# Layer 3's sum: one of eight one-hot tiles moves from VectorE to ScalarE

### What does this kernel compute?

```python
def _L3_gnn_ref(h, norm_vals, W, b, edge_index, edge_relation):
    dst = edge_index[0]
    src = edge_index[1]
    hs = h[src]
    outs = []
    for r in range(N_REL):          # N_REL = 4
        w = jnp.where(edge_relation == r, norm_vals, jnp.float32(0.0))
        msg = hs * w[:, None]
        outs.append(jax.ops.segment_sum(msg, dst, num_segments=n_nodes))
    hcat = jnp.concatenate(outs, axis=1)
    return hcat @ W + b
...
x = x + _L3_gnn_ref(h, edge_weight, L3_gnn_W, L3_gnn_b, edge_index, edge_type_4)
```

### Which lines change?

For each group DVE makes seven one-hot tiles by comparing, as before. ACT makes the eighth: it takes the absolute difference between the column numbers and the edge's place (Abs with a bias per partition), waits for it, and turns it in place into one-hot by relu(1 - that); then it makes its copy of the group two before. PE waits for a further semaphore before a group. DVE announces the edges' places by a semaphore that it waits for itself, and that ACT waits for as well.

```diff
--- before.py
+++ after.py
@@ -2080,13 +2080,15 @@
 
     d, r = c.d, c.r
     Q = 4
+    NV = 7
     with ExitStack() as ctx:
         sb = lambda n, s, t=F32: ctx.enter_context(nc.sbuf_tensor("t3" + n, s, t))
         ring, hot = sb("ring", [P, 4, G, GW], BF16), sb("hot", [P, 2, G, NR * P], BF16)
         small, part = sb("small", [P, 2, G]), sb("part", [P, 2, 2, 2 * GW])
         banks = ctx.enter_context(nc.psum_tensor("t3ps", [P, 4, 2, 512], F32))
         landed = [sem(f"t3_landed{q}") for q in range(4)]
-        summed, hot_ready, taken, added, step_done, go, dv = (sem("t3_" + n) for n in ("summed", "hot_ready", "taken", "added", "step_done", "go", "dve"))
+        summed, hot_ready, taken, added, step_done, go, small_ready, gap_ready, hot_a, dv = (
+            sem("t3_" + n) for n in ("summed", "hot_ready", "taken", "added", "step_done", "go", "small_ready", "gap_ready", "hot_a", "dve"))
         block = ctx.enter_context(nc.Block())
 
         @block.sync
@@ -2110,6 +2112,8 @@
                     pe.wait_ge(hot_ready, g + 1)
                     pe.wait_ge(taken, g + 1)
                     for k in range(NR):
+                        if k == 0:
+                            pe.wait_ge(hot_a, g + 1)
                         for b in range(G):
                             last = pe.matmul(banks[:, q, k // 2, k % 2 * GW:(k % 2 + 1) * GW], lhsT=hot[:, q % 2, b, k * P:(k + 1) * P], rhs=ring[:, q, b, :],
                                              start=b == 0, stop=b == G - 1, skip_group_check=True)
@@ -2122,30 +2126,48 @@
 
             def onehot(g, u):
                 v.wait_ge(summed, g + 3)
-                step(v.tensor_scalar(small[:, u, :], r.kind[:, bass.ds(g * G, G)], -256.0, None, ALU.add))
-                for b in range(G):
+                v.tensor_scalar(small[:, u, :], r.kind[:, bass.ds(g * G, G)], -256.0, None, ALU.add).then_inc(small_ready, 1)
+                v.wait_ge(small_ready, g + 1)
+                for b in range(NV):
                     last = v.tensor_scalar(hot[:, u, b, :], r.iota4[:, :], small[:, u, b:b + 1], None, ALU.is_equal)
                 last.then_inc(hot_ready, 1)
 
             onehot(0, 0)
             onehot(1, 1)
             with v.Fori(0, NG // Q - 1) as i:
-                step.enter(i, Q)
                 for q in range(Q):
                     onehot(i * Q + (q + 2), q % 2)
-            step.leave(NG // Q - 1)
             for q in range(2):
                 onehot(NG - 2 + q, q % 2)
 
         @block.scalar
         def _(act):
             act.sem_inc(added, 2)
-            with act.Fori(0, NG // Q) as i:
+
+            def onehot(g, u):
+                act.wait_ge(summed, g + 3)
+                act.wait_ge(small_ready, g + 1)
+                for b in range(NV, G):
+                    last = act.activation(hot[:, u, b, :], r.iota4[:, :], ACT.Abs, bias=small[:, u, b:b + 1], scale=-1.0)
+                last.then_inc(gap_ready, 1)
+                act.wait_ge(gap_ready, g + 1)
+                flat = hot[:, u, NV:, :].rearrange("p b f -> p (b f)")
+                act.activation(flat, flat, ACT.Relu, bias=1.0, scale=-1.0).then_inc(hot_a, 1)
+            onehot(0, 0)
+            onehot(1, 1)
+
+            def take(g, q):
+                act.wait_ge(summed, g + 5)
+                act.wait_ge(added, g + 1)
+                act.activation(part[:, q % 2, :, :], banks[:, q, :, 0:2 * GW], ACT.Copy).then_inc(taken, 1)
+            with act.Fori(0, NG // Q - 1) as i:
                 for q in range(Q):
-                    g = i * Q + q
-                    act.wait_ge(summed, g + 5)
-                    act.wait_ge(added, g + 1)
-                    act.activation(part[:, q % 2, :, :], banks[:, q, :, 0:2 * GW], ACT.Copy).then_inc(taken, 1)
+                    onehot(i * Q + (q + 2), q % 2)
+                    take(i * Q + q, q)
+            for q in range(Q):
+                if q < 2:
+                    onehot(NG - 2 + q, q)
+                take(NG - Q + q, q)
 
         @block.gpsimd
         def _(gp):
```

### What does the profiler show before the change?

The page is one execution under the profiler, slowest core; times in us unless marked ns, Lnnn a source line. Parts: engine busy times, 40 slices in busy tenths (PEclk is TensorE's granted clock), DMA queues, the critical chain, the costliest instruction groups (busy, mean ns, idle before and its releaser), DMA issues. The chain is left out here.

```text
span 17361.5 us, 353632 instructions
## 1 busy us (share of the span) xinstructions
PE 10833.4 (62%) x110431; PEld 8141.4 (47%) x110434; DVE 10139.8 (58%) x24683; ACT 5082.5 (29%) x9307; POOL 9968.3 (57%) x10359
## 2 busy tenths in 40 slices
PE   4888889999814444444443333388565566666667
PEld 3766666666512222222222333366455455556666
DVE  3222233333246666666665777677677766689997
ACT  1555533333201111111111555366200233321222
POOL 2777766666457777777776444255200455556564
PEclk9999999999955555555555555599655555579998
DMA  3444433333233333333332333244555122223332
GB/s 109 153 148 146 154 127 124 124 124 124 94 79 123 121 122 123 123 123 123 123 123 98 109 109 109 59 155 158 146 158 151 75 88 88 87 86 91 91 91 65
DMA packets 844998, 2006.20 MB, mean 116 GB/s; under 512 B 263701, under 2 KB 281077, under 8 KB 827278
## 3 DMA queue, kind: packets, MB, share of 16 engines
q1 hardware_dynamic: 410230, 923.88, 17.6%
q0 software_dynamic: 313120, 589.46, 11.3%
q10 hardware_dynamic: 121592, 492.18, 7.7%
HBM read 920.56 MB, written 1084.26 MB: 115 GB/s over the span
## 5 line engine op out<-in xcount | busy, mean ns | idle before, releaser
L1353 POOL DMA_INDIRECT records_dram<-e1rec,e1slot x3125 | 3405.1, 1090 | 989.3 <-issue 950.4
L652 POOL DMA_INDIRECT g0ring<-rows_dram,g0idx x3125 | 3015.1, 965 | 1594.1 <-issue 932.5
L1308 PE MATMUL e1gp<-e1w,e1hidden 97*128 97x96 f32 x3126 | 786.2, 433 | 2147.2 <-DVEq L1405 1936.4
L1308 PEld LDWEIGHTS e1gp<-e1w,e1hidden 97*128 97x128 f32 x3126 | 695.6, 327 | 2779.1 <-issue 2142.5
L2127 DVE TENSOR_SCALAR t3hot<-r_iota,t3small 128x512 bf16<-128x512 bf16 x4448 | 1741.0, 460 | 19.9
L908 DVE SCALAR_TENSOR_TENSOR g0state<-g0state,g0flag,g0ring 128x48 f32<-128x48 f32 x3125 | 840.9, 269 | 1442.7 <-DMA g0ring<-rows_dram,g0idx 1352.6
L2114 PE MATMUL t3ps<-t3ring,t3hot 128*128 128x144 bf16 x17792 | 1210.7, 227 | 628.5 <-DVE t3hot L2127 628.5
L2164 POOL TENSOR_TENSOR acc<-acc,t3part 128x192 f32 x1668 | 1083.4, 649 | 751.6 <-ACT t3part L2148 548.3
L2114 PEld LDWEIGHTS t3ps<-t3ring,t3hot 128*128 128x128 bf16 x17792 | 1108.1, 98 | 731.0 <-DVE t3hot L2127 731.0
L2067 POOL TENSOR_TENSOR g3rows<-g3msg,g3rows 128x384 bf16<-128x384 f32 x556 | 505.5, 909 | 1523.4 <-ACT g3rows L2057 1522.9
L896 DVE TENSOR_REDUCE r_pos<-g0ps 128x392 f32 (+1 forms) x784 | 444.2, 567 | 1480.7 <-PE g0ps L864 1480.7
(11 more groups left out here) (398 smaller groups left out, 26979.5 us busy)
## 6 DMA issues: line engine op xcount, KB each, us to landing
records_dram<-g0zero ACTq DMA_DIRECT2D x128, 1320.5 KB
s1ring<-records_dram SPq DMA_DIRECT2D x139, 1216.0 KB, 7.0
granules_dram<-e1zero ACTq DMA_DIRECT2D x128, 1251.0 KB, 6.9
t2ring<-granules_dram SPq DMA_DIRECT2D x556, 288.0 KB, 2.8
t3ring<-granules_dram SPq DMA_DIRECT2D x556, 288.0 KB, 2.8
spread_dram<-g0zero ACTq DMA_DIRECT2D x130, 1012.5 KB
e1spread<-spread_dram SPq DMA_DIRECT2D x130, 972.0 KB
state_dram<-g0state SPq DMA_DIRECT2D x130, 576.0 KB
```

What stands on the lines that cost most here:

```text
L652: gp.indirect_dma_start(ring[:, s, b, :], None, d.rows0, bass.IndirectOffsetOnAxis(ap=idx[:, s, b:b + 1], axis=0)).then_inc(gathered[s], 16)
L1308: last = pe.matmul(gp_ps[q][:, m * 2 * H:(m + 1) * 2 * H], lhsT=hidden[:, q, m * P:(m + 1) * P], rhs=w2[:, :], start=True, stop=True)
L1353: gp.indirect_dma_start(d.records, bass.IndirectOffsetOnAxis(ap=slot[:, s, b:b + 1], axis=0), rec[:, s, b, :], None).then_inc(scattered[s] ...
```

### What were the times without the change?

| | |
|---|---|
| time, median of 3 | 17352.95 us (17351.4 to 17355.74) |
| profiled execution, its time and its span | 17363.56 us, 17361.5 us |
| layer 3's matmuls, first start to last start | 15412.8 to 17219.3 us |
| DVE, PE, ACT, POOL busy in 16000 to 16500 us | 494.50, 334.38, 100.30, 299.77 us |
| granted clock of PE in that stretch | 1.00 |

### Faster or slower?

Change in run time: -0.52%.

The kernel takes 17262.57 us (17260.65 to 17266.61, 6 runs) against 17353.43 us before, a ratio of 0.9948 with a 95% interval of 0.9935 to 0.996. It is 91 us faster, 0.16 us for each of the 556 groups; the forecast was 190 us.

The account below looks back on a forecast made before the run. DVE was taken to bound layer 3's sum: one tile less cuts a group from 3.25 to about 2.90 us, so 556 x 0.342 = 190 us go from 17353.43 us. Predicted 17,162 us, between 17,130 and 17,205.

Parts of the forecast that it names:

- the forecast: Whole kernel: one of eight tiles taken off DVE saves 556 x 0.342 = 190 us.
- DVE sets the pace, and the other engines have room: Layer 3's sum: DVE bounds a group at 3.25 us; PE, POOL and ACT fit in the new 2.90 us.
- ACT's Abs and Relu on 512 columns: ACT's added work per group: estimated 0.7 and 0.6 us, with the copy about 1.95 us, with waits under 2.5.
- the 0.342 us counted: DVE's one-hot tile in layer 3: the median tile's time, 0.342 us, goes from each group, not 0.39.
- the price of working beside POOL: DVE beside POOL's additions in layer 3: some 0.4 us a group, which stays after the change.
- the late copy is paid once at the end: ACT's copy comes some 2.5 us later; four PSUM banks leave PE ahead, so 2 to 3 us once.

### Why the direction was right and the size was not

**Right: DVE sets the pace, and the other engines have room.** With seven tiles DVE's idle time before its tiles is 17.3 us in 1500, and PE still waits 442 us for them. ACT's Abs and Relu on 512 columns were estimated at 0.7 and 0.6 us; they took 0.722 and 0.630, with the copy 1.98 of a group's 3.08 us.

**Main cause: a tile on DVE was worth 0.20 us a group, not the 0.342 us counted.** With the eighth tile simply left out, ACT idle between early copies, the kernel took 17245.53 us instead of 17354.27: 108.7 us, or 0.196 us a group. Of the 0.262 us that such a tile takes by itself, about 0.06 us came back as longer hold-up by POOL's additions. ACT's work cost something too: with eight tiles still on DVE and ACT doing its Abs and Relu on a spare tile, the kernel took 17373.87 us, 19.6 us more than before. The two together make 108.7 - 19.6 = 89 us, measured 91.

**The step that failed, first half: a record's length was taken for a price.** The prediction counted the median tile's record, 0.342 us, as what goes. But DVE's records overlap: with POOL's additions left out, a tile's record lasts 0.348 us and the next tile starts after 0.262 us. Of the forecast that is (0.342 - 0.262) x 556 = 44 us. The kernel before shows the same between two additions, three tiles in 0.86 us.

**Second half: the price of working beside POOL was put at 0.4 us a group that stays.** It is 0.95 us before: at 0.262 us a tile, eight tiles, the last record's tail (0.348 - 0.262) and the edges' places need 2.34 of DVE's 3.29 busy us a group, and the rest is hold-up. Leaving POOL's additions out took 0.85 us off each group. Nor did the price stay: counted in the same way it is 1.04 us after the change, which takes back (1.045 - 0.949) x 556 = 53 us. Of this about 0.06 us a group shows without any work on ACT, with the eighth tile left out (1.01 us), and 0.03 us came with ACT's work and late copies. Together 190 - 44 - 53 = 93 us, against 91 measured. This sum closes almost by construction, since the hold-up is what is left over of DVE's busy time; what stands by itself is the 0.262 us, the 0.85 us and the 0.20 us.

**A smaller term.** The prediction held that the late copy is paid once at the end, 2 to 3 us (its 17,162 us leaves even these out). With eight tiles still on DVE, ACT's work and the late copies cost 19.6 us, about 0.035 us in every group.

**What was not the main cause, though the profile pointed at it.** After the change DVE's short operation on the edges' places rose from 0.157 to 0.358 us in the mean, because almost every second one starts inside an addition of POOL and ends 0.03 us after it; by itself that is 0.201 x 556 = 112 us. With ACT's order turned round, copy first, it was back at 0.158 us, yet the kernel took 17249.85 us, only 13 us less: the tiles had grown from 2.767 to 2.954 us a group. Three additions a group hold DVE up by 0.95 to 1.04 us, whichever instructions they meet. Which instruction's record carries the hold-up says little about the time.

The Trainium skill, "SBUF — State Buffer", section "Who interferes with whom", says that DVE's tensor_scalar can enter modes that use two ports, and that in such a mode it and a GpSimd instruction exclude each other, so that the later one blocks fully. The traces agree that DVE is held up: a 0.16 us operation took 0.57 us and ended 0.03 us after the addition of 0.66 us that it met. They do not show that an addition's whole record is closed to DVE: three additions have 899.7 / 462 = 1.95 us of records a group before, and DVE loses 0.95 us. In which mode DVE's operations ran, no run shows.

What stays open: why the hold-up is dearer with seven tiles was read from where the additions start in the traces. In the kernel before, every second group has its first addition start with the short operation, before a tile can run, and lasts 3.19 us instead of 3.31; with the eighth tile left out, no group has this saving. That was not tried by setting the start alone.

### What carries over to other kernels?

Price an instruction taken off a bounding engine by the time from its start to the next one's start, where nothing disturbs the engine, and not by a record's median: 0.262 against 0.342 us here, and 0.39 in the disturbed stage. The trace of the kernel before can already show it. If a second engine holds the bounding one up, look for that price in the second engine's instructions: here it did not shrink with the first engine's work, and it moved to other records when the phase moved. So compare the sum over all of the engine's records, not the one that grew. Here leaving POOL's additions out was worth 0.85 us a group, more than four times what a tile was worth.

### What was not expected of the hardware?

DVE's 128x512 bf16 tile in a row of its kind takes 0.262 us from start to start while its record says 0.348 us, and one that meets an addition of POOL takes up to 0.73 us in the changed kernel. An operation on 128x8 elements, 0.16 us alone, took up to 0.575 us when it met one. POOL's 128x192 addition varied too, from 0.586 to 0.815 us. And the interplay settles into a rhythm: groups of 3.31 and 3.19 us in turn before, mostly 3.46 and 2.69 us in turn after.
